# A graph network's adjacency build: every fifth group of narrow one-hots moves from VectorE to GpSimd

### What does this kernel compute?

```python
def gcn_layer(h, W, b, g, beta):
    h = h @ W
    msg = w[:, None] * h[col]
    h = jax.ops.segment_sum(msg, row, num_segments=n) + b
    return jax.nn.relu(_layer_norm(h, g, beta))
...
    edge_index = jnp.stack([src, dst])
    x = _layernorm(x + _L0_gnn_ref(x, ..., src, dst), axis=-1)
    x = _layernorm(x + _L1_gnn_ref(x, edge_index, L1_gnn_W, L1_gnn_b), axis=-1)
    x = _layernorm(x + _L2_gnn_ref(x, edge_index, L2_gnn_eps, ...), axis=-1)
    x = _layernorm(x + _L3_gnn_ref(x, edge_index, edge_type_8, ...), axis=-1)
    return x
```

### What was edited?

GpSimd makes the narrow one-hots of groups 4, 9, 14 and so on (49 of 245), a step at a time: one `tensor_scalar` of 128 x 128 against the column of that step, which makes 193 instructions, placed between the gates, five groups ahead as on VectorE. They lie in the same slots, but step by step instead of interleaved, and TensorE reads them by that other view. VectorE leaves these groups out. The low part is stored a second time in float32, by one more `tensor_copy` in `expand`, which runs twice. Before it opens gate g, GpSimd waits, where group g + 5 is its own, until the matmuls have crossed step 4(g - 2), and then makes four one-hots.

```diff
--- before.py
+++ after.py
@@ -17,6 +17,7 @@
 WA, WA_LOG2 = 16, 4
 REGS = 32
 GATES, ENDS = 8, 8
+POOL_EVERY = 5
 EVERY, FROM = 6, 120
 BUF_LOG2 = 10
 WORDS = 8
@@ -153,6 +154,7 @@
         code = zT[:, JA:2 * JA]
         NWORD = -(-JA // FIELDS)
         NGATE = -(-JA // 4)
+        low = zT[:, 0:JA]
         lo = zT[:, 3 * JA - JA // 2 - 1:3 * JA].bitcast(F16)
         end_row = zT[0:1, 3 * JA:3 * JA + NWA].bitcast(I32)
         word_row = zT[32:33, 2 * JA:2 * JA + NWORD].bitcast(I32)
@@ -199,6 +201,7 @@
         iota = sb("iota", [P, NC], F16, own)
         iota4 = sb("iota4", [P, P, LG], F16, own)
         lo_hot = sb("lo_hot", [P, NLO, P, LG], F16, own)
+        lo_steps = lo_hot.rearrange("p s n k -> p s (n k)").rearrange("p s (k n) -> p s k n", n=P)
         hi_hot = sb("hi_hot", [P, NHI, NC], F16, own)
         own.close()
 
@@ -279,8 +282,8 @@
         iotas_set, till_set, till_sum, ends_row, words_set, weight_set, gates_set, gate, pad_zero = (
             sem(n) for n in ("iotas_set", "till_set", "till_sum", "ends_row", "words_set", "weight_set", "gates_set", "gate",
                              "pad_zero"))
-        low_dve, high, crossed, evicted, window_free, selfed = (
-            sem(n) for n in ("low_dve", "high", "crossed", "evicted", "window_free", "selfed"))
+        low_dve, low_pool, high, crossed, evicted, window_free, selfed = (
+            sem(n) for n in ("low_dve", "low_pool", "high", "crossed", "evicted", "window_free", "selfed"))
         group_out, group_turned, reload_first, reload_rest = (
             sem(n) for n in ("group_out", "group_turned", "reload_first", "reload_rest"))
         last_turned, last_act, counted, degree_read, in_degrees, rows_done, selfed_back = (
@@ -314,6 +317,9 @@
 
         PICKS = [(a0, min(CH, JA - a0)) for a0 in range(0, JA, CH)]
         SUMS_OF = {0: [S_LO], 1: [S_HI, TYPE], 2: [D_LO, D_HI], 3: [TILE, BUF]}
+
+        def by_pool(g):
+            return g % POOL_EVERY == POOL_EVERY - 1
 
         def steps_of(g):
             return range(g * LG, min((g + 1) * LG, JA))
@@ -537,13 +543,17 @@
                 if j % 4 == 0:
                     e.wait_ge(gate, j // 4 + 1)
                 if j % LG == 0:
-                    e.wait_ge(low_dve, g + 1)
+                    n = (g + 1) // POOL_EVERY
+                    if by_pool(g):
+                        e.wait_ge(low_pool, LG * (n - 1) + len(steps_of(g)))
+                    else:
+                        e.wait_ge(low_dve, g + 1 - n)
                 if j % 2 == 0:
                     e.wait_ge(high, min(j + 2, JA))
                 word = e.snap(words[w % WORDS], min_val=0, max_val=NWIN ** FIELDS - 1)
                 c = word // NWIN ** (j % FIELDS) % NWIN
-                low = lo_hot[:, g % NLO, :, j % LG]
-                e.matmul(banks[:, bass.ds(c, 1), 0:NC].rearrange("p o n -> p (o n)"), low,
+                low_now = lo_steps[:, g % NLO, j % LG, :] if by_pool(g) else lo_hot[:, g % NLO, :, j % LG]
+                e.matmul(banks[:, bass.ds(c, 1), 0:NC].rearrange("p o n -> p (o n)"), low_now,
                          hi_hot[:, j % NHI, :], start=False, stop=True, skip_group_check=True).then_inc(crossed, 1)
 
             def count(k):
@@ -821,7 +831,20 @@
             gate_regs = [e.alloc_register(f"gate{i}") for i in range(GATES)]
             least = e.alloc_register("least_free")
             e.wait_ge(gates_set, 1)
+            def low_hots(g):
+                if g < NG_LO and by_pool(g):
+                    if g >= NLO:
+                        e.wait_ge(crossed, (g - NLO + 1) * LG)
+                    for j in steps_of(g):
+                        e.tensor_scalar(lo_steps[:, g % NLO, j % LG, :], iota[:, 0:P], low[:, j:j + 1], None,
+                                        ALU.is_equal).then_inc(low_pool, 1)
+
+            e.wait_ge(iotas_set, 2)
+            e.wait_ge(planned, len(PICKS))
+            for g in range(AHEAD_LO):
+                low_hots(g)
             for g in range(NGATE):
+                low_hots(g + AHEAD_LO)
                 if g % GATES == 0:
                     n = min(GATES, NGATE - g)
                     e.load(gate_regs[0:n], gate_row[:, g:g + n])
@@ -1266,6 +1289,8 @@
                 at_in = own.up()
                 e.tensor_copy(lo[:, a0:a0 + n], sets[0][:, 0:n]).then_inc(own_dve, 1)
                 own.up()
+                e.tensor_copy(low[:, a0:a0 + n], sets[0][:, 0:n]).then_inc(own_dve, 1)
+                own.up()
                 e.wait_ge(own_dve, at_at)
                 e.tensor_tensor(WIN, st, AT, ALU.subtract).then_inc(own_dve, 1)
                 at_win = own.up()
@@ -1335,7 +1360,7 @@
                                     ALU.is_equal).then_inc(high, 1)
 
             def low_hots(g):
-                if g < NG_LO:
+                if g < NG_LO and not by_pool(g):
                     if g >= NLO:
                         e.wait_ge(crossed, (g - NLO + 1) * LG)
                     k, n = g * LG, len(steps_of(g))
```

### What did one profiled run look like?

One profiled execution on the slowest core, in us unless ns is written; L12 is line 12 of the kernel. 1 busy time (PEld: TensorE's weight loads), 2 busy tenths in 40 slices (PEclk: granted clock), 3 DMA queues, 4 the chain that ended last, 5 costly groups with the idle time before them and its releaser, 6 DMA issues.

```text
span 3023.3 us, 58937 instructions
## 1 busy us (share of the span) xinstructions
PE 1952.5 (65%) x13009; PEld 1169.8 (39%) x13009; DVE 1940.5 (64%) x7043; ACT 452.3 (15%) x979; POOL 1493.5 (49%) x1553
## 2 busy tenths in 40 slices
PE   4677779998954588878886459944444444444447
PEld 1233345454432355555664247722222222222227
DVE  5999976896334688878887556644444444444445
ACT  1455531111130000000000015500000000000003
POOL 3000000000036777777777751167777777777772
PEclk9888879999975699999997559955555555555558
DMA  3345430026012233333332211122222222222221
GB/s 73 94 121 120 118 96 1 1 85 187 1 60 62 60 81 81 83 81 85 82 85 66 54 41 71 78 63 54 53 54 53 54 53 54 54 54 54 53 54 29
DMA packets 187668, 204.32 MB, mean 68 GB/s; under 512 B 110588, under 2 KB 155277, under 8 KB 187234
## 3 DMA queue, kind: packets, MB, share of 16 engines
q0 software_dynamic: 46560, 95.32, 12.7%
q1 hardware_dynamic: 120918, 85.48, 10.3%
q10 hardware_dynamic: 19884, 19.74, 2.6%
HBM read 141.49 MB, written 39.29 MB: 60 GB/s over the span
## 4 chain that ended last, share of the span: by engine, by line
POOL 34%; PE 19%; DVE 17%; issue 14%; DMA 12%; SPq 3%; ACT 1%; ACTq 1%; POOLq 0%; DVEq 0%
POOL adj L850 34%; DMA adj<-table,adj 11%; DVE hi_hot L1334 6%; PE banks L574 4%; PE banks L589 4%; PE banks L728 3%; DVE lo_hot L1342 2%; SPq L456 2%; PE banks L740 2%; DVE deg_in L1502 2%; PE banks L780 2%; PE banks L713 1%; ACTq L933 1%; PE banks L659 1%; PE banks L525 1%
## 5 line engine op out<-in xcount | busy, mean ns | idle before, releaser
L850 POOL DMA_INDIRECT adj<-table,adj x1453 | 1404.9, 967 | 478.5 <-issue 402.0
L684 PE MATMUL banks<-adj,hot 128*128 x3908 | 758.1, 266 | 811.0 <-DVE hot L1629 339.7
L1655 DVE TENSOR_TENSOR adj<-adj,banks 128x129 f32 x1954 | 562.8, 288 | 746.0 <-PE banks L684 715.1
L684 PEld LDWEIGHTS banks<-adj,hot 128*128 128x128 f16 x3908 | 398.3, 102 | 1179.7 <-issue 1088.5
L1629 DVE TENSOR_SCALAR hot<-adj 128x128 f16<-128x128 f16 x1954 | 520.2, 267 | 1.5
L659 PE MATMUL banks<-split,zT 128*128 128x256 f16 x2775 | 398.2, 276 | 51.0 <-DVE zT L1638 37.7
L546 PE MATMUL banks<-hi_hot,lo_hot 128*128 128x400 f16 x977 | 248.0, 384 | 100.8 <-DVE hi_hot L1334 63.3
L659 PEld LDWEIGHTS banks<-split,zT 128*128 128x128 f16 x2775 | 244.5, 98 | 85.7 <-issue 38.4
L1638 DVE TENSOR_TENSOR zT<-zT,blocks 128x640 f16<-128x640 f16 x555 | 268.9, 484 | 0.0
L1334 DVE TENSOR_SCALAR hi_hot<-iota,zT 128x400 f16<-128x400 f16 x977 | 250.1, 314 | 21.1 <-PE banks L546 21.0
L589 PE MATMUL banks<-adj,split 128*128 128x512 f16 (+1 forms) x1078 | 217.0, 360 | 0.0
(11 more groups left out here) (256 smaller groups left out, 1602.7 us busy)
## 6 DMA issues: line engine op xcount, KB each, us to landing
adj<-table,adj POOLq DMA_INDIRECT x1453
adj_copy<-adj SPq DMA_DIRECT2D x24, 800.0 KB, 3.9
zT<-scr_sources ACTq DMA_DIRECT2D x111, 160.0 KB
adj<-adj_copy SPq DMA_DIRECT2D x6, 2176.0 KB, 15.9
table<-adj SPq DMA_DIRECT2D x25, 512.0 KB, 2.6
adj<-adj_copy SPq DMA_DIRECT2D x1, 3072.0 KB, 10.4
adj<-adj_copy SPq DMA_DIRECT2D x3, 1024.0 KB, 15.4
table<-split SPq DMA_DIRECT2D x6, 256.0 KB, 2.3
```

The source lines that it names most:

```text
L684: m = e.matmul(bank[j % NSUM][:, 0:b - a], hot[:, j % NHOT, :], edge[:, a:b], start=(q == 0), stop=(q == 1), skip_group_check=True)
L850: e.indirect_dma_start(gath[:, (t + which) % NG, 0:2 * D], None, table, bass.IndirectOffsetOnAxis(ap=index[:, which, t:t + 1].bitcast(U32) ...
L1655: e.tensor_tensor(a, a, bank[j % NSUM][:, 0:D + 1], ALU.add).then_inc(accumulated, 1)
```

### How long did it take before?

| | before |
|---|---|
| median of 3 runs (lowest to highest) | 3025.33 us (3024.56 to 3026.11) |
| the profiled execution's own time | 3025.15 us |
| span in the profile | 3023.3 us |
| busy: PE, DVE, ACT, POOL | 1952.5, 1940.5, 452.3, 1493.5 us |
| build of the adjacency (steps' one-hots) | 84.0 to 418 us |

### What was expected?

The prediction took VectorE to set the build's pace. From 3025.3 us it took 16.2 for freed groups and added 9.5 for contention and 1.1 for the extra copy: 3019.7 us, range 3006 to 3042 us.

### Faster or slower?

Change in run time: +0.68%.

| | before | changed | ratio, 95% interval |
|---|---|---|---|
| median us (lowest to highest) | 3024.52 (3021.44 to 3026.11), 8 runs | 3045.22 (3041.62 to 3048.18), 8 runs | 1.0068 [1.0057, 1.0079] |
| span of the profiled execution | 3023.3 | 3038.6 | |
| last matmul of the build ends at | 419.2 | 433.7 | |

The changed kernel is 20.7 us slower. Of the profiled execution's 15.3 us, 14.6 lie in the build, whose last matmul ends that much later; the stages behind it together take 0.7 us more.

What follows compares the result with a forecast made beforehand.

Steps and rivals of the forecast that it cites:

- 16.2 us freed on VectorE: In the build, each of 49 narrow groups removed from VectorE frees 0.33 us to the next instruction's start, 16.2 us in all.
- 9.5 us of contention: In the build, each of GpSimd's 193 instructions slows VectorE by 0.049 us, priced from scalings at the kernel's end; 9.5 us.
- 1.1 us for an extra copy: The extra copy out of PSUM costs about 0.55 us to the next start, twice: 1.1 us.
- nothing for later gates: GpSimd's four instructions take about 2.5 us before a gate, TensorE's eight steps about 2.7 us; it just fits, no cost.
- The prediction's own slow case: In the build, VectorE loses 0.16 us to each GpSimd instruction, 31 us, giving 3041 us; slower by over 0.2% had 0.28.

### Why was the prediction wrong?

The prediction was 3019.7 us, 5.6 us faster than before (3025.3), from three terms: 16.2 us freed on VectorE, 9.5 us of contention, 1.1 us for an extra copy; it counted nothing for later gates. (A gate is GpSimd's signal that lets TensorE begin the next four steps of the build; a step multiplies a narrow with a wide one-hot, and a group is the narrow one-hots of four steps.) Measured were 3045.2 us, 20.7 us slower. The runs split that into three parts, each by a ratio to the kernel before, times 3027 us: VectorE freed of the groups, with the extra copy and gates in time, -9.1 us; GpSimd's 193 one-hots, +17.3 us; late gates, +12.4 us. Together 20.6 us. By the intervals each part is known to some 3 to 5 us.

**The main cause has two parts.** First, GpSimd's one-hots hold VectorE up by more than what VectorE was freed of. With gate registers loaded in time, the kernel took 3035.0 us with GpSimd's one-hots and 3016.9 us with them left out, and VectorE's 977 wide one-hots were busy for 267.1 us in the one and 249.4 us in the other. Second, the wait that the change puts in front of every fifth gate takes away the lead that hid GpSimd's register loads. That wait alone, put into the kernel before with no work moved, cost 11.2 us (3037.2 us); taking the late gates away gave back 12.4 us with GpSimd's one-hots and 11.8 us without them. Of the 26.2 us between the predicted gain of 5.6 and the measured loss of 20.6, the late gates, put at nothing, are the largest part (12.4 us); the contention came out 7.8 us dearer, and the freed time less the copy 6.0 us smaller.

**The step that VectorE sets the pace and each group taken from it frees 0.33 us: right in kind, the size was off.** The distance from a narrow group to the next instruction stayed 0.33 us. But 48 groups left out, with gates in time and with the extra copy, gave 9.1 us, where the same reckoning gives 48 x 0.33 - 1.1 = 14.7 us. Of the 5.6 us between, 3.6 us show as more idle time of VectorE in front of TensorE (24.7 us against 21.1): it stood there 11 times in place of 8. That with a lighter load it runs into the limit of its slots sooner when TensorE pauses is the likely reason, not a tested one. The remaining 2.0 us are less than the measurement can tell (9.1 us stands for 5.8 to 12.1). The extra copy cost what was predicted: its two instructions took 0.60 and 0.55 us to the next start.

**The step that contention costs 0.049 us for each GpSimd instruction: the term was mis-sized by nearly two.** It was 17.7 us of wide one-hots for the 189 instructions in which the two runs differ, 0.094 us each. From its start to the next instruction's, a wide one-hot of the changed kernel took 236 ns with no GpSimd instruction beside it and 277 ns with one. The price was taken from the kernel's end, where GpSimd's scalings of 128 x 128 run beside VectorE's; but there VectorE stood for 5.9 of those 15 us, waiting for TensorE:

```profile
L1830 DVE BATCH_NORM_STATS2 stats<-banks 128x6 f32<-128x128 f32 x6 | 1.8, 299 | 5.9 <-PE banks L780 5.9
```

In the build it is busy nearly always. That this idle time made the price look low is argued, not tested; the instructions differ in type and size as well. GpSimd paid too: 776 ns for one where the scaling had taken 625. The prediction's own slow case (0.16 us each) had the right direction and a price 1.7 times too high. That it gave 3041 us, near the measured time, was luck: 31 us of contention stood in for the 17.3 that there were and for late gates. The Trainium skill, page "SBUF — State Buffer", section "Who interferes with whom", has the two engines share one pair of ports under an exclusive lock, taken by VectorE's copies and `tensor_scalar` in their two-port modes and, on the read side, by a `tensor_tensor` with two SBUF inputs, and says that the one that comes second "fully blocks". The trace agrees that VectorE's `tensor_scalar` is held up beside GpSimd's (at most 429 ns against 329 before). It does not agree for the narrow groups, a `tensor_tensor` with two SBUF inputs: each took 334 ns to the next start, beside GpSimd's instructions (84 times) as without them (109 times). And it bounds the price: the 776 ns of a GpSimd instruction cost VectorE 94 ns, so here nothing like the whole of the instruction's duration is blocked.

**The step that GpSimd's four instructions take 2.5 us before a gate opens, TensorE needs 2.7 us for the eight steps in between, so nothing is lost: it had the wrong work in front of the gate, and something was lost.** GpSimd's queue does not wait for its one-hots. It hands them over and goes on to the gate: in the trace four that begin at 94.0 us run until 97.1, and five gates open from 94.1 to 94.7. What was overlooked is in the same loop: a load of eight registers at every eighth gate. Before, gates ran as far ahead of TensorE as windows were free (gate 24's load began at 107.7 us, the gate opened at 109.7, and its step began at 116.6), and even its longest load, of 6.2 us, left its gate open 6.6 us ahead of the step. The change holds the gate until TensorE is eight steps, about 2.7 us, in front of it. Now the load begins at 113.9 us, takes 6.2 us, and TensorE stands from 116.1 to 120.5 us. Six such pauses, 20.3 us in sum, cost 12.4 us; the three long ones cost all of it that the intervals can tell, since with those gone and the three of about 2 us kept the kernel took as long (3035.6 us) as with all six gone (3035.0 us).

**Why the load is long just there.** Alone it takes 1.83 us; begun while SyncE issues the transposing DMA of a finished group of windows, 5.28 us on average (16 loads), until 1.5 us behind the end of that issue at the median. Groups finish every eight windows, about 40 steps; GpSimd's groups come every 20. Tied to TensorE's position by the wait, the loads meet the transposes 16 times in 29; in the kernel before twice in 30, and 16 times in 30 once the wait alone was added to it. Two reasons that seemed as good fell. The load does not wait behind the one-hots: with GpSimd making none, it is as long and the pauses stay. It does not wait for ScalarE's register loads: with 7 of those in place of 25, and none of them at that time, it still took 6.2 us at step 96. With plain copies in place of the transposes (the blocks left unturned) the changed kernel stood 8.3 us above the kernel before with the same copies, in place of 20.7; the loads still took up to 4.4 us, so the bulk DMA of a group lengthens them, and the transpose most. By which path the two meet, no run shows.

A sideline of the pauses: TensorE's granted clock over the build fell from 0.89 to 0.84, and its matmuls were busy 252.0 us in place of 247.8. Behind the pause of 4.4 us at step 96, it was 0.50 of full speed (the level of 1.2 GHz) from 120.4 to 124.6 us.

### What carries over to other kernels?

Ahead of moving work onto an idle engine, read what that engine's queue already does for others and how far ahead it does it; a new wait in front of it can take a lead that hid something slow, and cost more than the move is worth (here 11.2 us for the wait alone against 9.1 us freed). Put register loads where nothing waits for them, ahead of such a wait. And price the contention of two engines beside a victim that is as busy as the real one: here a price taken beside one that was idle for 5.9 of 15 us came out at half.

### What did the runs show of the hardware?

- A load of eight registers took 1.83 us on GpSimd when no group of windows was being moved, 0.23 us for each; one of a single register took 0.29 us, those of five 0.56 to 1.17 us. The Trainium skill, page "Runtime: NRT & Kernel Launch", section "Instruction fetch mechanics", gives some 200 ns for each register, even in bulk, for loads of such registers at launch, and the trace comes near it. Beside a transposing DMA the same load took 4.5 to 6.2 us in most cases.
- The same holds for the other engines: ScalarE's load of eight window ends took 4.7 us at the median; 23 of its 25 run into the transpose of the group that its eviction has just completed, the other two took 2.0 and 0.9 us, and with plain copies the median was 4.2 us; TensorE's pauses at steps 128, 448 and 768 were 6.3 to 7.0 us with transposes and 4.6 to 4.7 us with copies in the kernel before. With copies it took 3012.1 us, 15 us less, of which the registers' loads on the way of gates and windows are a part that was not measured apart.
- Over the long wait for a gate in the changed kernel the DMA engines were fully busy and TensorE did nothing (columns: us, then busy us and count of PE, PEld, DVE, ACT, POOL, then granted clock, DMA share, GB/s):

```profile
112.00:116.20 4.20, 3.82 (x20) 1.91 (x17) 4.20 (x16) 1.15 (x3) 2.31 (x5) 1.00 0.58 196
116.20:120.40 4.20, 0.00 (x0) 0.00 (x0) 2.42 (x10) 2.57 (x6) 0.58 (x1) 0.79 1.00 194
120.40:124.60 4.20, 4.13 (x13) 1.91 (x14) 3.56 (x13) 2.09 (x5) 0.00 (x0) 0.50 0.00 0
```
